# Exponent tables split ahead of their turns, and the out-projection's weight loaded whole and split in place

**Profiler page.** The page is one execution under the profiler, slowest core; times in us unless marked ns, Lnnn a source line. Parts: engine busy times, 40 slices in busy tenths (PEclk is TensorE's granted clock), DMA queues, the critical chain, the costliest instruction groups (busy, mean ns, idle before and its releaser), DMA issues. The chain is left out here.

```text
span 1150.5 us, 14799 instructions
## 1 busy us (share of the span) xinstructions
PE 1048.1 (91%) x4886; PEld 822.8 (72%) x4886; DVE 797.8 (69%) x1114; ACT 403.8 (35%) x681; POOL 200.0 (17%) x207
## 2 busy tenths in 40 slices
PE   5999999997688888888876899999999999999998
PEld 2767888875465666565655788888888888888886
DVE  4764948396488888889854566847576775847576
ACT  3442525245344443534333332313232232323221
POOL 1100000211346464645430000000000000000000
PEclk8999999999799999999987999999999999999999
DMA  5761333234334343334275020303135230302001
GB/s 186 228 205 43 106 96 109 64 101 128 123 101 133 100 132 107 131 117 132 91 229 210 19 74 0 109 0 109 35 110 184 70 112 0 109 0 91 0 1 74
DMA packets 74927, 114.25 MB, mean 99 GB/s; under 512 B 5201, under 2 KB 46161, under 8 KB 74897
## 3 DMA queue, kind: packets, MB, share of 16 engines
q1 hardware_dynamic: 65632, 87.66, 23.7%
q0 software_dynamic: 8544, 24.91, 6.8%
q10 hardware_dynamic: 720, 1.31, 0.4%
HBM read 78.20 MB, written 35.65 MB: 99 GB/s over the span
## 5 line engine op out<-in xcount | busy, mean ns | idle before, releaser
L79 PE MATMUL ps<-gT_h,gu_h 128*128 128x512 f32 x512 | 201.1, 393 | 10.3 <-DVE gu_l L1481 6.8
L80 PE MATMUL ps<-gT_l,gu_h 128*128 128x512 f32 x512 | 200.6, 392 | 0.0
L81 PE MATMUL ps<-gT_h,gu_l 128*128 128x512 f32 x512 | 200.4, 391 | 0.0
L1549 DVE TENSOR_TENSOR hid<-sg,ps 128x512 f32<-128x512 f32 x64 | 43.8, 686 | 144.1 <-PE ps L81 95.8
L79 PE MATMUL ps<-hT_h,win_h 128*128 128x512 f32 (+1 forms) x304 | 125.1, 411 | 7.0 <-ACT xraw L621 4.1
L80 PE MATMUL ps<-hT_l,win_h 128*128 128x512 f32 (+1 forms) x304 | 122.3, 402 | 0.0
L81 PE MATMUL ps<-hT_h,win_l 128*128 128x512 f32 (+1 forms) x304 | 121.1, 398 | 0.0
L79 PEld LDWEIGHTS ps<-gT_h,gu_h 128*128 128x128 f32 x512 | 97.0, 189 | 31.4 <-issue 7.1
L81 PEld LDWEIGHTS ps<-gT_h,gu_l 128*128 128x128 f32 x512 | 97.0, 189 | 20.3
L80 PEld LDWEIGHTS ps<-gT_l,gu_h 128*128 128x128 f32 x512 | 97.1, 190 | 20.1
L79 PE MATMUL ps<-dn_h,hs_h 128*128 128x512 f32 x256 | 100.0, 391 | 2.0 <-DVE hs_l L1531 2.0
(11 more groups left out here) (191 smaller groups left out, 1872.9 us busy)
## 6 DMA issues: line engine op xcount, KB each, us to landing
xz_scratch<-stage SPq DMA_DIRECT2D x72, 256.0 KB, 2.3
ffn_raw<-w_gu SPq DMA_DIRECT2D x32, 512.0 KB, 3.4
xz<-xz_scratch SPq DMA_DIRECT2D x16, 640.0 KB, 3.9
xz<-xz_scratch SPq DMA_DIRECT2D x16, 512.0 KB, 3.6
ffn_raw<-w_down SPq DMA_DIRECT2D x16, 512.0 KB, 4.3
win_raw<-w_in SPq DMA_DIRECT2D x8, 580.0 KB, 4.9
xblk<-x POOLq DMA_DIRECT2D x4, 1024.0 KB, 7.7
wm<-w_mod POOLq DMA_DIRECT2D x4, 1024.0 KB, 6.2
```

The costliest lines, as they stand in the source:

```text
L79: pe.matmul(out, lh, rh, start=(start and i == 0), stop=False)
L80: pe.matmul(out, lh, rl, start=False, stop=False)
L81: last = pe.matmul(out, ll, rh, start=False, stop=(stop and i == n - 1))
L1549: dve.tensor_tensor(hid[:, j, :], sg[:, j % 2, :], up_bank[j % 2], ALU.mult)\
```

**Old kernel.**

| what | value |
|---|---|
| median of three runs | 1151.96 us |
| the profiled execution: its own time, and its span | 1152.52 us, 1150.5 us |
| busy share of the span | TensorE 91%, VectorE 69%, ScalarE 35%, GpSimd 17% |
| granted TensorE clock, mean | 0.966 |
| step between products in the undisturbed stretch (evacuations at 205.75, 208.53, 211.31 us) | 2.78 us |
| eight transposes of a table quarter (L767): the third quarter, each of the others | 1.58 us, 1.09 us |
| a block of x, 1024 KB: issue to landing, median | 7.7 us |
| a piece of the modulation weight, 1024 KB: issue to landing, median | 6.2 us |
| DMA throughput in the four busiest neighbouring slices of 2.5 us between 30 and 130 us | 362, 392, 377, 225 GB/s |

**Reference program.**

```python
mod = (silu(c) @ w_mod).reshape(1, 6, 1, 512)             # sa, ca, ga, sb, cb, gb
h = layernorm(x) * (1 + ca) + sa                          # x: 2048 rows of 512
zxbcdt = h @ in_proj_w.T                                  # 2320 columns: z, x, B, C, dt of 16 heads
dt = softplus(zxbcdt[..., -16:] + dt_bias)
xBC = silu(causal_conv4(xBC))
dA_cs = cumsum(dt * -exp(A_log))                          # within a chunk
Lmat = where(tril, exp(dA_cs[:, None] - dA_cs[None, :]), 0)
y = Y_diag(C, B, Lmat, x * dt) + Y_off(C, state, exp(dA_cs)) + x * D_skip
y = rmsnorm(y * silu(z)) * norm_w
x = x + clamp_gate(ga) * (y @ out_proj_w.T)               # out_proj_w: 512 x 1024
h = layernorm(x) * (1 + cb) + sb
out = x + clamp_gate(gb) * (two_of_four(silu(h @ w_gate) * (h @ w_up)) @ w_down)
```

**Patch.** The running sums and the differences are rounded to a high part and a low part before they are put into the tables, so the four quarters are transposed and copied, with no split behind the transpose. The softplus chain is moved to the start of the last block and the sums to its product 5; the quarters are turned behind products 8, 9, 10 and 12, in two pairs of banks. The out-projection's weight is loaded whole (one DMA of 2 MB), scaled in place ahead of the last block, rounded by ScalarE in four pieces behind products 12, 14, 15 and 16, and the low part is written over it. For this the two weight tiles change places in memory, the tables are blanked behind the sixth modulation product, and GpSimd loads blocks 2 and 3 of x after that and after the weight's load. In the scan the first fade of the state is replaced by a memset.

```diff
-        wm = over("wm", [P, 2, KT, D], mx.wo_h_at)
-        xblk = over("xblk", [P, TT, D], mx.wo_l_at)
+        wm = over("wm", [P, 2, KT, D], mx.wo_l_at)
+        wo_f = over("wo_f", [P, CT, D], mx.wo_l_at)
+        xblk = over("xblk", [P, TT, D], mx.wo_h_at)
...
+        table_bank = [[ps[:, 6, :], ps[:, 7, :]], turn_bank]
...
 @block.gpsimd
                 load_wm(5)
-                with pool.Fori(2, NB) as b:
-                    load_x(b)
-                    inverse_deviation(pool, sem, "p", b, mv, rstd, neghalf, eps)
                 pool.wait_ge(sem("win_low"), NWP)
-                pool.wait_ge(sem("dt_turned"), NB + 1)
+                pool.wait_ge(sem("mod_product"), 6)
                 pool.memset(by_row[:, :, :], 0.0).then_inc(sem("tables_blank"), 1)
                 pool.memset(by_col[:, :, :], 0.0).then_inc(sem("tables_blank"), 1)
...
-                for t in range(3):
-                    pool.dma_start(wo_raw[:, t, :], w_out[t]).then_inc(sem("wo_first"), 16)
-                for t in range(0, CT, 2):
-                    pool.wait_ge(sem("wo_high"), t + 1)
-                    pool.tensor_tensor(mx.wo_l[:, t, :], wo_s[:, 0, :], mx.wo_h[:, t, :], ALU.subtract)\
-                        .then_inc(sem("wo_split_even"), 1)
+                pool.dma_start(wo_f[:, :, :], w_out.rearrange("t p d -> p t d")).then_inc(sem("wo_loaded"), 16)
+                with pool.Fori(2, NB) as b:
+                    load_x(b)
+                    inverse_deviation(pool, sem, "p", b, mv, rstd, neghalf, eps)
...
 def place_sums():
+                    dve.tensor_copy(by_row_r[:, :, 0:NCH], sums.rearrange("p c h -> p h c")).then_inc(sem("sums_high"), 1)
                     dve.wait_ge(sem("dt_logged"), 1)
-                    for lo in (0, 32):
-                        dve.tensor_copy(by_row[:, :, lo:lo + NCH], sums.rearrange("p c h -> p h c"))
-                        dve.tensor_tensor(by_col[:, :, lo + NH:lo + 2 * NH], log_dt, sums, ALU.subtract)
+                    dve.tensor_tensor(d, ln, turn_bank[0][:, 0:NC], ALU.subtract).then_inc(sem("sums_high"), 1)
+                    dve.wait_ge(sem("sums_high"), 1)
+                    dve.tensor_tensor(by_row[:, :, 32:32 + NCH], sums.rearrange("p c h -> p h c"),
+                                      by_row_r[:, :, 0:NCH].bitcast(F32), ALU.subtract).then_inc(sem("rows_placed"), 1)
...
-                def low_table(q):
...
+                def scale_weights():
+                    dve.wait_ge(sem("wo_loaded"), 16)
+                    dve.wait_ge(sem("mod_row"), 6)
                     for t in range(CT):
+                        ins = dve.scalar_tensor_tensor(out=wo_f[:, t, :], in0=wo_f[:, t, :], scalar=nw[:, t:t + 1],
+                                                       in1=modrow[:, 2, :], op0=ALU.mult, op1=ALU.mult)
...
+                        if not has_next and t == 0:
+                            add_dt_bias(b)
+                            softplus_exponent()
+                            softplus_ratio()
+                            softplus_end()
+                        if not has_next and t == 2:
+                            place_sums()
...
+                scale_weights()
                 block_body(NB - 1, False, None)
-                weights_out()
+                for k in range(CT // 2):
+                    low_weights(k)
...
 @block.scalar
-                def high_table(q):
+                def keep_table(q):
                     for half in range(2):
-                        act.activation(flat[:, half * 512:(half + 1) * 512], ps[:, 6 + half, :], ACT.Copy,
-                                       scale=keep_low[:, q // 2:q // 2 + 1]).then_inc(sem("table_high"), 1)
+                        act.activation(flat[:, half * 512:(half + 1) * 512], table_bank[q % 2][half], ACT.Copy)\
+                           .then_inc(sem("table_kept"), 1)
...
+                    lag = 3 if has_next else 5
                     for j in range(NJ):
                         evacuate(b, j)
+                        if not has_next and j == 3:
+                            softplus_logs()
+                        if lag <= j < lag + NXBC:
+                            activate(b, j - lag)
...
                         if not has_next and j == 7:
+                            decays()
+                        if not has_next and j in (9, 10, 11, 13):
+                            keep_table((9, 10, 11, 13).index(j))
+                        if not has_next and j in (12, 14, 15, 16):
+                            round_out((12, 14, 15, 16).index(j))
...
 @block.tensor
-                        if not has_next and j == 14:
+                        if not has_next and j == 5:
                             pe.wait_ge(sem("dA_made"), 1)
...
-                        if not has_next and j >= 15:
-                            turn_table(j - 15)
+                        if not has_next and j in (8, 9, 10, 12):
+                            turn_table((8, 9, 10, 12).index(j))
...
 scan stage, @block.gpsimd
+                pool.memset(faded[:, :], 0.0).then_inc(sem("state_faded"), 1)
                 weigh_left(0, 0)
                 skip_part(0, 0)
-                fade(0)
```

More of the change, by code:

```diff
@@ L87, in __init__ @@
     def __init__(self, nc, sb):
+        self.wo_l = sb("wo_l", [P, CT, D], F32R)
+        self.wo_l_at = nc.sbuf_top
         self.wo_h = sb("wo_h", [P, CT, D], F32R)
         self.wo_h_at = nc.sbuf_top
-        self.wo_l = sb("wo_l", [P, CT, D], F32R)
-        self.wo_l_at = nc.sbuf_top
         self.seg_rows = sb("seg_rows", [P, NH, P], F32R)
@@ L123, in build @@
         after = sb("after", [P, P])
-        keep_low = sb("keep_low", [P, 2])
         ones = sb("ones", [P, P])
@@ L149, in build @@
             project_stage(nc, sem, sb, ps, x, w_in, w_out, conv_w, conv_b, dt_bias, a_log, d_skip, norm_w, c, w_mod,
-                          xz_dram, ident, upto, after, keep_low, ones, neghalf, eps, modrow, modcol, dt, mx,
+                          xz_dram, ident, upto, after, ones, neghalf, eps, modrow, modcol, dt, mx,
                           over, g_at)
@@ L215, in project_stage @@
 def project_stage(nc, sem, sb0, ps, x, w_in, w_out, conv_w, conv_b, dt_bias, a_log, d_skip, norm_w, c, w_mod,
-                  xz_dram, ident, upto, after, keep_low, ones, neghalf, eps, modrow, modcol, dt, mx, over, steps_at):
+                  xz_dram, ident, upto, after, ones, neghalf, eps, modrow, modcol, dt, mx, over, steps_at):
     with ExitStack() as st:
@@ L224, in project_stage @@
         raw = over("win_raw", [P, 2, KT, WP], tables_at)
-        dtT = over("dtT", [P, TB], tables_at + 2 * KT * WP * 4)
+        dtT = over("dtT", [P, TB], mx.decays_at)
         hT_h = over("hT_h", [P, 2, KT, TB], steps_at, F32R)
         hT_l = over("hT_l", [P, 2, KT, TB], steps_at + 2 * KT * TB * 4, F32R)
-        wm = over("wm", [P, 2, KT, D], mx.wo_h_at)
-        xblk = over("xblk", [P, TT, D], mx.wo_l_at)
-        xn = over("xn", [P, 2, D], mx.wo_l_at + TT * D * 4)
-        hT = over("hT", [P, 2, D], mx.wo_l_at + (TT + 2) * D * 4)
+        wm = over("wm", [P, 2, KT, D], mx.wo_l_at)
+        wo_f = over("wo_f", [P, CT, D], mx.wo_l_at)
+        xblk = over("xblk", [P, TT, D], mx.wo_h_at)
+        xn = over("xn", [P, 2, D], mx.wo_h_at + TT * D * 4)
+        hT = over("hT", [P, 2, D], mx.wo_h_at + (TT + 2) * D * 4)
         xraw = sb("xraw", [P, NXBC, TAPS - 1 + TB])
@@ L240, in project_stage @@
         csilu = sb("csilu", [P, KT])
-        cwide = over("cwide", [P, KT, P], mx.decays_at)
+        cwide = over("cwide", [P, KT, P], tables_at + 2 * KT * WP * 4)
         nw = sb("nw", [P, CT])
@@ L249, in project_stage @@
         dA = over("dA", [P, NC], steps_at + 2 * KT * TB * 4)[:, :]
-        wo_raw = over("wo_raw", [P, 3, D], steps_at + 2 * KT * TB * 4 + NC * 4)
-        wo_s = conv
         by_row = over("by_row", [P, NH, P], mx.seg_rows_at)
         by_col = over("by_col", [P, NCH, P], mx.seg_cols_at)
+        by_row_r = over("by_row_r", [P, NH, P], mx.seg_rows_at, F32R)
+        by_col_r = over("by_col_r", [P, NCH, P], mx.seg_cols_at, F32R)
         idle = sb("idle", [P, 1])
@@ L320, in _ @@
                                    pattern=[[-1, P]], channel_multiplier=1).then_inc(sem("const_made"), 1)
[L321 to L328, removed]
                 pool.affine_select(out=upto[:, :], in_=ones[:, :], compare_op=ALU.is_ge, fill=0.0, base=0,
@@ L374, in _ @@
                                    pattern=[[0, 16], [-2, 64]], channel_multiplier=1).then_inc(sem("tables_blank"), 1)
-                pool.wait_ge(sem("product_ready"), (NB - 1) * NJ + 1)
-                for t in range(3):
-                    pool.dma_start(wo_raw[:, t, :], w_out[t]).then_inc(sem("wo_first"), 16)
-                for t in range(0, CT, 2):
-                    pool.wait_ge(sem("wo_high"), t + 1)
-                    pool.tensor_tensor(mx.wo_l[:, t, :], wo_s[:, 0, :], mx.wo_h[:, t, :], ALU.subtract)\
```

(118 more changed lines are left out.)

**Outcome.** Run time stayed within half a per cent, up by 0.44%.

The changed kernel takes 1157.18 us (median of five runs, 1156.82 to 1158.64), the kernel before 1151.96 us. The ratio is 1.0044, 95% interval 1.0029 to 1.0058: slower by about 5 us.

What follows compares the result with a forecast made beforehand. TensorE was taken to set the pace of the projection stage, 19 products a block, 2.78 us apart. A loss of about 16 us in block 1 against a gain of about 11 us made it 5 us slower: 1157 us, 1150 to 1164.

Steps and rivals of the forecast that it cites:

- loss of 16 us in block 1: Block 1 of the projection: x's block 2 lands late, TensorE's turn moves by 12 to 17 us, slower matmuls follow; about 16 us.
- gain of 11 us at the end of the projection: Last block: tables split ahead, so the scan starts at 280 to 281 us instead of 291.58 us; about 11 us gained.
- The chain of the loss: Block 1: blanking from 99.8 us takes 11.2 us, 2 MB then 1 MB share one queue, x lands at 121 to 126 us.
- The slow matmuls behind the wait: Block 1: matmuls behind TensorE's wait run slower at first, costing about 2 us more.
- wait of about 3 us for the softplus chain: Last block of the projection: the one wait counted there once the tables are split ahead, about 3 us.
- scan that starts at 280 to 281 us: End of projection: last product near 276 us, then its evacuation and store, scan start at 280 to 281 us, before 291.58 us.
- table load of Exp: End of the projection: a table load that takes up to 1 us off the gain of about 11 us.
- The way to the other side: Block 1: if x landed by 117 us, loss 9 us against gain 12 us, 1149 us; faster was given 0.15.

**Why the prediction was right.**

The change was forecast to be 5 us slower, at 1157 us, as the sum of a loss of 16 us in block 1 and a gain of 11 us at the end of the projection. It is 5.2 us slower, and both terms are there: between the two traces 15.07 us are lost up to the last block and 11.86 us gained at the end of the projection. A third term, 1.54 us lost in the scan, was not forecast. The mechanism was right, but that the total came so close is partly luck: the loss was put 0.9 us too high and the gain 0.9 us too low, and these two errors nearly cancel the missing 1.5 us.

**The main cause is TensorE's wait for x's block 2.** The change has GpSimd blank the tables and load the whole weight before it loads this block. In the changed kernel TensorE waits 14.13 us at one place in block 1, in the kernel before 0.73 us. With this load alone issued early again, 3.80 us of the wait were left, the kernel took 1147.79 us and was faster than the one before by 0.4% (0.26 to 0.54%): the rest of the change is a gain, and this wait turns it into a loss.

**The chain of the loss.** The steps forecast were: blanking cannot begin before the last modulation product is done, at 99.8 us; it takes 11.2 us; 2 MB and 1 MB then go through one queue; x lands at 121 to 126 us; the turn of the block's first tile (its transposes by TensorE) moves by 12 to 17 us. Blanking began at 100.23 us, the weight's load was issued at 110.88 us, VectorE's wait for x ended at 122.50 us, the turn moved by 13.7 us. That the queue counts, and not the blanking alone, was an assumption about the order of the transfers; the runs bear it out: with the two loads exchanged, still behind the blanking, x's statistics began at 116.51 us, the wait was 8.10 us, and the kernel took 1152.65 us. The Trainium skill, page "DMA: Bandwidth & Descriptors", section "Two DMAs through the same engine are not ordered", says that the descriptors of one queue of a DMA engine start in order but overlap. The traces agree as far as they go: 1 MB took 10.7 us from issue to landing behind the 2 MB and 5.6 us in front of them.

**The slow matmuls behind the wait.** They were put at about 2 us. The transposes behind the wait took 1.11 us instead of 0.65 us, and over five us from there the granted clock was 0.69, against 1.00 in the kernel before. The last block began 15.07 us late, of which the longer wait is 13.4 us; the 1.7 us left hold the slow matmuls and a start that was 0.3 us later already ahead of the wait.

**The gain at the end** was put at 11 us and measured 11.86 us. The forecast's parts were a wait of about 3 us for the softplus chain (2.96 us measured), no wait of a turn (none), and a scan that starts at 280 to 281 us if the last block starts in time (294.79 - 15.07 = 279.7 us). The table load of Exp, for which up to 1 us was set aside, is there with 1.28 us at 294.01 us, but cost nothing: ScalarE's first exponential of the scan moved by 3.21 us, no more than the scan's first matmul. Of the gain, the runs show what it is not: with the quarters turned as late as before, still split ahead, the ratio was the changed kernel's own, 1.0044; with the weight's rounding put behind the last evacuation the scan began 2.9 us later behind it. What is left, about 9 us, falls to the round trips between turn, split and next turn that are gone. This is argued from the two traces (four waits of TensorE ahead of its turns before, 5.5 us together, none after, and a stage that ended with ScalarE's and VectorE's work and now ends with the last store); no run put the split back alone. The moved softplus chain gives none of it to TensorE's waits: the new wait of 2.96 us stands against one of 2.76 us for an evacuation by ScalarE, which the kernel before had in this block and the changed one has not.

**The way to the other side** was judged too well. The forecast said that with x landed by 117 us the loss would be 9 us against a gain of 12 us, and the kernel would take 1149 us (the gain in its main sum was 11 us, which makes 1150 us). With the two loads exchanged, VectorE waited for x until 116.51 us, and the kernel took 1152.65 us, level with the one before, ratio 1.0006 (0.9995 to 1.0016). In that trace the last block began 9.1 us late, as had been said; the end gained 12.3 us; but 2.4 us went in the scan. The trace is of one of the fastest of its ten executions, 1151.11 us (1151.03 to 1155.12); the four with a mean granted clock of 0.962 to 0.964 instead of 0.967 took 1152.90 us or more.

**What the forecast did not have:** 1.54 us more in the scan. They stand at a wait of 2.98 us that both kernels have; behind it the granted clock over the next stretch was 1.00 before and 0.90 after, for the same 81 matmuls. It is no fixed price of the change: in the trace with the weight's rounding behind the last evacuation the same stretch ran at 1.00 again. And VectorE's eight gate instructions got slower beside the blanking, 7.9 us from the first to the last (104.04 to 111.94 us) instead of 4.8 us (103.74 to 108.53 us); in the changed kernel that was hidden by the wait for x, and with x loaded early it was the larger part of the 3.80 us of wait that remained.

**What to carry to other kernels.**

When work is moved forward on a side engine, list what else stands in that engine's order behind it: here a load that had always been early stood behind 11 us of blanking and 2 MB in the same queue, and one wait of 14 us outweighed a gain of 12 us. A load that the next block needs belongs ahead of everything that only the end of the stage needs. Judge each stretch by itself in the trace, since a total that hardly moves can hold two large terms.

**What the runs showed of the hardware that was not expected.**

- The same wait does not always cost the same. In the last block TensorE waited 2.96 us for VectorE in the changed kernel and in every variant of it. Behind it the granted clock over 10 us was 1.00 in the changed kernel and with the two loads exchanged, 0.83 with x's load early or the turns late, 0.68 with the blanking behind the statistics or the weight's rounding late: some of that time at 1.2 GHz instead of 2.4 GHz. Between 1.00 and 0.68 lie 2.86 us for the same products. Each of these figures is from one execution; whether the edit decides it or the execution was not tried. Executions of one kernel do differ: with the two loads exchanged the mean granted clock was 0.962 to 0.967 in ten executions, and they took 1151.03 to 1155.12 us. Two kernels that differ by less than about 3 us should be compared over several executions, and with these stretches side by side.
- GpSimd's memsets and selects slow VectorE. A tensor-scalar of 128x512 took up to 1.25 us instead of 0.43 us beside the selects, and a normalisation 2.40 us instead of 0.54 us beside the memsets; a scalar-tensor-tensor took up to 1.44 us instead of 0.69 us beside the selects. Not every pair does: three scalar-tensor-tensors of the convolution took 2.33 us beside a memset, the same as without it. The Trainium skill, page "GPSIMD Engine Reference", section "1. Specifications", says that GpSimd shares its SBUF interfaces with VectorE, with contention for instructions in a two-port mode or with two SBUF inputs. The numbers beside the selects agree; in which mode the tensor-scalars ran no trace here shows.
